# TensorE's order behind the first attention: a query half and a low-rank product between the transposes of batches 4 to 7

## The chip, the cores and the metric

One core of one Trainium2 chip runs the whole program. The metric is the device time of one execution in microseconds (us). Lower is better, and the time is given as the median of several executions.

## The reference, cut to what matters

The input x holds 8 batches of 128 rows and 512 columns. Four layers follow one another; each adds an attention block and then a feed-forward block to x, and each block begins with a layer norm. The change lies in layer 0, where the attention ends and the feed-forward block begins:

```python
x = x + _L0_xattn_ref(_layernorm(x), ctx_4096, ...)
x = x + _L0_ffn_ref(_layernorm(x), ...)

def _L0_ffn_ref(x, W_org, lora_down, lora_up, lora_keys, Wq):
    base = einsum('bsi,oi->bso', x, W_org)
    q = einsum('bi,ki->bk', x.mean(axis=1), Wq)
    coeffs = softmax(einsum('bk,ek->be', q, lora_keys) / sqrt(K))
    h = einsum('bsi,eir->bser', x, lora_down)
    delta = einsum('be,bser,ero->bso', coeffs, h, lora_up)
    return base + delta
```

There are 8 experts of rank 64, so `lora_down` is a matrix of 512 by 512. The mean over a batch's rows is taken behind the product with Wq.

## The kernel before, in words

**Data.** x stays in SBUF as `x` (128 partitions, 8 batches, 512 columns). A product in full precision is made of three matmuls, because both operands are kept as a high and a low part: high by high, high by low and low by high (`product`, lines 36 to 38). One product over 512 input columns with 512 moving columns is 4 chunks of 3, that is 12 matmuls. Two halves of four batches each (512 moving columns a half) cover the 1024 rows.

**The seam.** Each engine runs a list of instructions that is written out by hand, in order, and waits on semaphores. At the end of the attention, TensorE computes the last output product of the 8 batches (`last_out`, line 827, into banks 0 to 5, then 0 and 1 again). For each batch, VectorE adds it to x (`add_last`, line 1174) and takes the statistics (`spread`, lines 88 and 217). GpSimd makes the reciprocal root and the shift (`root`, lines 222 to 227), and ScalarE writes the normalised batch into `l0f_xn` (`scale`, line 235), which has four slots. TensorE transposes it with four matmuls (`turn_x` calls `turn`, line 242). ScalarE copies the bank as the high part (`high`, line 249), and VectorE subtracts to get the low part (`low`, line 254); both go to `l0f_xt`. The banks of the transposes are 6, 7, 2, 3, 4, 5, 6, 7 for batches 0 to 7. Batches 6 and 7 wait until the banks of batches 0 and 1 are read.

TensorE's list in the seam is: `last_out` 0 to 5, `turn_x` 0 and 1, `last_out(6)`, `turn_x` 2 and 3, `last_out(7)`, `turn_x` 4 to 7, then `L0Ffn.tensor`.

ScalarE's list behind the attention is: high parts and scalings alternately, ending in scale 4, scale 5, high 4, scale 6, high 5, scale 7, high 6, high 7. Then it splits the weights `w_org`, scales the query (line 345), takes the softmax's exponentials (line 347) and splits `w_up`. VectorE's ends in `add_last` 5 to 7, low 4 to 7, and then `L0Ffn.vector`.

**The feed-forward block.** `L0Ffn.tensor` starts with `query_half(0)`: 12 matmuls into bank 2, on the transposed batches 0 to 3. It waits for `xt_copied`, the count of low parts done. `low_rank(0)` is 12 matmuls into bank 0, also on batches 0 to 3; it waits until VectorE has read `last_out(6)` out of bank 0. `query_half(1)` into bank 3 and `low_rank(1)` into bank 1 need batches 4 to 7. Then follow the expert scores (line 381), `low_rank(2)`, the transposes of the coefficients, `low_rank` 3 to 7, and the output products with `w_org` and `w_up`, which wait for all split weights (`by_pool`). A barrier of all engines ends the block, and the attention of layer 1 starts behind it.

Of the kernel before, what the change touches and what calls it, by code (L numbers as in the profile page):

```python
# [13 lines left out]
B = 8  # L14
# [3 lines left out]
BH = B // 2  # L18
# [6 lines left out]
def wait(eng, sem, value):  # L25

    if not (isinstance(value, int) and value <= 0):
        eng.wait_ge(sem, value)


def product(pe, out, lhs, rhs, start, stop):


    if len(lhs) == 1:
        return pe.matmul(out, lhs[0], rhs[0], start=start, stop=stop)  # L35
    pe.matmul(out, lhs[0], rhs[0], start=start, stop=False)  # L36
    pe.matmul(out, lhs[0], rhs[1], start=False, stop=False)  # L37
    return pe.matmul(out, lhs[1], rhs[0], start=False, stop=stop)  # L38
# [6 lines left out]
class Core:  # L45
# [50 lines left out]
    def sem(self, name):  # L96
        handle = self.nc.alloc_semaphore(name=name)
        self.held.append(handle)
        return handle
# [168 lines left out]
class L0Ffn:  # L268
# [80 lines left out]
        for n in range(5, 8):  # L349
            self.high(act, n)  # L350

    def tensor(self, pe, added, first_added):
        core, bank, xt, h, ring = self.core, self.core.bank, self.xt, self.h, self.RING
        w_q, w_down, w_org, w_up = self.w_q, self.w_down, self.w_org, self.w_up

        def query_half(half):
            pe.wait_ge(core.xt_copied, B * self.norm.n + (half + 1) * BH)
            for c in range(DC):
                mm = product(pe, bank[2 + half][:, :], [w_q[s][:, c, :] for s in range(2)],
                             [xt[s][:, c, half * HALF:(half + 1) * HALF] for s in range(2)], c == 0, c == DC - 1)  # L360
            mm.then_inc(self.query_full, 1)

        def low_rank(n):
            j, half = n // 2, n % 2
            wait(pe, self.ring_drained, n - 3)
            for c in range(DC):
                mm = product(pe, bank[ring[n % 4]][:, :], [w_down[s][:, c, j * P:(j + 1) * P] for s in range(2)],
                             [xt[s][:, c, half * HALF:(half + 1) * HALF] for s in range(2)], c == 0, c == DC - 1)
            mm.then_inc(self.ring_full, 1)

        pe.wait_ge(self.by_pool, 1)
        query_half(0)
        pe.wait_ge(self.by_pool, 3)
        pe.wait_ge(added, first_added + 6)
        low_rank(0)
        query_half(1)
        pe.wait_ge(added, first_added + 7)
        low_rank(1)
        pe.wait_ge(self.keys_loaded, 16)
        pe.wait_ge(self.query_done, 1)  # L380
        product(pe, bank[3][0:B, 0:self.E], [self.query[:, :]], [self.keys[:, :]], True, True).then_inc(self.scores_full, 1)
        low_rank(2)
        pe.wait_ge(self.coef_done, 1)
        for j in range(self.EC):
            mm = product(pe, bank[2][:, j * B:(j + 1) * B],
                         [self.coef[:, 2 * j:2 * j + 2, :].rearrange("b e r -> b (e r)")],
                         [core.ident[0:B, 0:B]], True, True)
        mm.then_inc(self.coef_full, 1)
        for n in range(3, 8):
            low_rank(n)  # L390
        pe.wait_ge(self.by_pool, 7)
        for b in range(B):
            part = slice(b * P, (b + 1) * P)
            wait(pe, self.ring_drained, 8 + b - 3)
            for c in range(DC):
                product(pe, bank[ring[b % 4]][:, :], [xt[s][:, c, part] for s in range(2)],
                        [w_org[s][:, c, :] for s in range(2)], c == 0, False)
            if b == 0:
                pe.wait_ge(self.ring_drained, 8)
            for j in range(self.EC):  # L400
                mm = product(pe, bank[ring[b % 4]][:, :], [h[s][:, j, part] for s in range(2)],
                             [w_up[s][:, j, :] for s in range(2)], False, j == self.EC - 1)
            mm.then_inc(self.ring_full, 1)
# [45 lines left out]
def l0_layer(core, dram):  # L449
# [4 lines left out]
    with ExitStack() as ctx:  # L454
# [4 lines left out]
        with ExitStack() as later:  # L459
            ffn = L0Ffn(core, dram, later)  # L460
# [39 lines left out]
        ring_full, ring_drained = sem("ring_full"), sem("ring_drained")  # L500
# [24 lines left out]
        ADDED = OUT_LAST + 1  # L525
# [11 lines left out]
        with nc.Block() as block:  # L537
# [154 lines left out]
            def _(pe):  # L692
# [149 lines left out]
                def last_out(b):  # L842
                    pe.wait_ge(h_drained, 2 * LAST + b // BH + 1)
                    if b >= 6:
                        pe.wait_ge(ring_drained, ADDED + b - 6)
                        out_of_head(b, 0)
                    out_of_head(b, 1).then_inc(ring_full, 1)

                def turn_x(b):
                    if 2 <= b < 6:  # L850
                        pe.wait_ge(ring_drained, ADDED + b)
                    if b >= 6:
                        pe.wait_ge(core.xt_copied, B + b - 5)
                    ffn.norm.turn(pe, b)
# [6 lines left out]
                turn_x(2)  # L861
                turn_x(3)
                last_out(7)
                for b in range(BH, B):
                    turn_x(b)
                ffn.tensor(pe, ring_drained, ADDED)

            @block.scalar
            def _(act):
# [2004 lines left out]
```

## Time and profile before

| | |
|---|---|
| median of 3 executions | 1924.56 us (1923.71 to 1925.32) |
| the profiled execution's own time | 1925.09 us |
| its span, from the first to the last instruction | 1923.4 us |
| TensorE busy | 1822.1 us, 95% of the span |
| VectorE busy | 1357.4 us, 71% |
| ScalarE busy | 616.3 us, 32% |
| GpSimd busy | 613.0 us, 32% |
| mean granted TensorE clock | 0.978 of full speed |

The span is read from the trace; 1.7 us of the execution's own time lie around it. All times in the rows below count from the span's start. A row of the timeline has a start, a duration, the engine (PE is TensorE, DVE is VectorE, ACT is ScalarE, POOL is GpSimd), the line, and what is written from what; in square brackets stand the idle time of the engine ahead of the instruction and what ended it. Matmuls are pipelined: one of 512 columns shows 0.39 us, and the next starts 0.23 us after it.

### The profile page before, as it was taken

Reading aid. Unit: us, or ns where it says so; the run is one execution under the profiler, and the core shown is the slowest. Engines: PE = TensorE matmul, PEld = TensorE weight load, DVE = VectorE, ACT = ScalarE, POOL = GpSimd, SP = SyncE. Lnnn points to the kernel's source line nnn. Section 1 sums busy time; section 2 is a strip of 40 time slices with the busy share of each in tenths; the row PEclk is TensorE's granted clock in tenths of the full one; section 3 lists DMA queues with packets and bytes.
Section 4 is the critical chain, followed back from the end, with each engine's and each line's share of the span. In section 5 each row is a group of like instructions: output and inputs, shape, how many; then the busy total and the mean of one; then the engine's idle time right before and its main releaser. Section 6 shows DMA issues by size and latency. Waiting matters only on the chain. (4 is left out here: it accounts for less than half of the span.)

```text
span 1923.4 us, 28949 instructions
## 1 busy us (share of the span) xinstructions
PE 1822.1 (95%) x10418; PEld 1541.8 (80%) x10418; DVE 1357.4 (71%) x2786; ACT 616.3 (32%) x1720; POOL 613.0 (32%) x328
## 2 busy tenths in 40 slices
PE   7999999999999999998999978879899999999996
PEld 6898888888888888886876645675878888888885
DVE  5666666666666666665448846788778888888876
ACT  4312222212222122223036633530343443333330
POOL 6522333233322233324050014434433333233320
PEclk9999999999999999999999988989999999999998
DMA  4100111111110011120010011010111110010101
GB/s 169 61 20 33 49 50 48 50 48 50 48 50 34 16 48 48 51 75 22 1 44 1 1 51 58 23 61 1 45 34 34 34 42 33 22 44 33 33 12 55
DMA packets 29878, 78.43 MB, mean 41 GB/s; under 512 B 3856, under 2 KB 10704, under 8 KB 29424
## 3 DMA queue, kind: packets, MB, share of 16 engines
q1 hardware_dynamic: 29808, 77.50, 12.0%
q8 instruction: 44, 0.72, 0.2%
q14 instruction: 26, 0.21, 0.0%
HBM read 75.39 MB, written 2.10 MB: 40 GB/s over the span
## 5 line engine op out<-in xcount | busy, mean ns | idle before, releaser
L623 POOL TENSOR_TENSOR l0x_comb<-l0x_neg,l0x_bias 128x1024 f32<-128x1024 f32 x32 | 76.5, 2392 | 428.5 <-DVE l0x_probs L990 305.2
L888 ACT ACTIVATE l0x_probs_t<-bank 128x512 f32<-128x512 f32 x32 | 19.1, 598 | 541.6 <-PE bank L739 541.6
L2503 POOL TENSOR_TENSOR l3x_q<-l3x_q,l3x_cross 128x512 f32<-128x512 f32 x64 | 89.8, 1408 | 199.8 <-DVE l3x_q L1692 199.8
L38 PE MATMUL bank<-l0x_w_v_hi,ctx_lo 128*128 128x256 f32 x512 | 144.9, 283 | 0.0
L37 PE MATMUL bank<-l0x_w_v_lo,ctx_hi 128*128 128x256 f32 x512 | 144.9, 283 | 0.0
L36 PE MATMUL bank<-l0x_w_v_hi,ctx_hi 128*128 128x256 f32 x512 | 144.9, 283 | 0.0
L874 ACT ACTIVATE l0x_probs<-l0x_probs,l0x_top 128x129 f32<-128x129 f32 x256 | 99.4, 390 | 61.1 <-DVE l0x_top L994 61.1
L2634 ACT ACTIVATE l3x_probs<-l3x_probs,l3x_top 128x128 f32<-128x128 f32 x256 | 99.1, 389 | 37.5 <-DVE l3x_top L2703 37.4
L615 POOL TENSOR_TENSOR l0x_w_qk_lo<-l0x_raw_qk,l0x_w_qk_hi 128x1024 fp32r<-128x1024 f32 x31 | 75.2, 2425 | 110.0 <-ACT l0x_w_qk_hi L881 110.0
L36 PE MATMUL bank<-l3x_qin_hi,l3x_w_q_hi 128*128 128x512 f32 x256 | 106.0, 414 | 3.1 <-PEq L121 3.1
L36 PE MATMUL bank<-l0x_qin_hi,l0x_w_qk_hi 128*128 128x512 f32 x256 | 105.4, 412 | 3.1 <-DVE l0x_qin_lo L1125 1.6
L36 PE MATMUL bank<-ctx_hi,l0x_w_qk_hi 128*128 128x512 f32 x256 | 100.7, 393 | 7.9 <-DVE ctx_lo L1101 7.9
L1026 DVE TENSOR_TENSOR x<-x,bank 128x512 f32<-128x512 f32 x120 | 82.1, 684 | 33.2 <-PE bank L38 33.2
L36 PE MATMUL bank<-l3x_w_o_hi,l3x_heads_hi 128*128 128x512 f32 x256 | 99.8, 390 | 1.5 <-issue 1.5
L37 PE MATMUL bank<-ctx_lo,l0x_w_qk_hi 128*128 128x512 f32 x256 | 100.6, 393 | 0.0
L37 PE MATMUL bank<-l3x_qin_lo,l3x_w_q_hi 128*128 128x512 f32 x256 | 100.5, 393 | 0.0
L38 PE MATMUL bank<-ctx_hi,l0x_w_qk_lo 128*128 128x512 f32 x256 | 100.5, 392 | 0.0
L38 PE MATMUL bank<-l3x_qin_hi,l3x_w_q_lo 128*128 128x512 f32 x256 | 100.4, 392 | 0.0
L38 PE MATMUL bank<-l0x_qin_hi,l0x_w_qk_lo 128*128 128x512 f32 x256 | 100.0, 391 | 0.0
L37 PE MATMUL bank<-l0x_qin_lo,l0x_w_qk_hi 128*128 128x512 f32 x256 | 99.9, 390 | 0.0
L38 PE MATMUL bank<-l3x_w_o_hi,l3x_heads_lo 128*128 128x512 f32 x256 | 99.6, 389 | 0.0
L37 PE MATMUL bank<-l3x_w_o_lo,l3x_heads_hi 128*128 128x512 f32 x256 | 99.6, 389 | 0.0
(467 smaller groups left out, 5235.1 us busy)
## 6 DMA issues: line engine op xcount, KB each, us to landing
l0x_raw_qk<-L_qk_dram SPq DMA_DIRECT2D x31, 512.0 KB, 4.7
l0x_raw_v<-L_v_dram SPq DMA_DIRECT2D x16, 512.0 KB, 5.4
l0x_raw_o<-L_o_dram SPq DMA_DIRECT2D x16, 512.0 KB, 5.2
l3x_raw<-L_q_dram SPq DMA_DIRECT2D x16, 512.0 KB, 3.5
l3x_raw<-L_o_dram SPq DMA_DIRECT2D x16, 512.0 KB, 3.5
kv_raw<-L_kv_dram SPq DMA_DIRECT2D x8, 512.0 KB, 3.5
l0x_ctx_raw<-ctx_t_dram SPq DMA_DIRECT2D x4, 512.0 KB, 6.2
x<-x_dram SPq DMA_DIRECT2D x8, 256.0 KB, 7.8
```

The lines of the kernel that those rows point to most:

```text
L36: pe.matmul(out, lhs[0], rhs[0], start=start, stop=False)
L37: pe.matmul(out, lhs[0], rhs[1], start=False, stop=False)
L38: return pe.matmul(out, lhs[1], rhs[0], start=False, stop=stop)
L615: pool.tensor_tensor(f(w[1]), f(raw), as_f32(f(w[0])), ALU.subtract).then_inc(ready, 1)
L623: pool.tensor_tensor(comb[:, :, :], neg[:, :, :], bias[:, j:j + 1, :].to_broadcast([P, B, P]), ALU.add).then_inc(comb_ready, 1)
L874: act.activation(probs[j][:, b, :], probs[j][:, b, :], ACT.Exp, bias=top[:, b:b + 1], accum_out=row_sum[:, b:b + 1]).then_inc(exp_done, 1)
L888: act.activation(probs_t[:, 0:BH, :], bank[6][:, :].rearrange("p (b n) -> p b n", b=BH), ACT.Copy).then_inc(t_act, 1)
L1026: dve.tensor_tensor(x[:, b, :], x[:, b, :], bank[b % 4][:, :], ALU.add).then_inc(ring_drained, 1)
L2503: pool.tensor_tensor(dst[:, part], dst[:, part], cross[n][:, :], ALU.add).then_inc(rotated, 1)
L2634: act.activation(probs[j % 2][:, b, :], probs[j % 2][:, b, :], ACT.Exp, bias=top[:, b:b + 1], accum_out=row_sum[:, b:b + 1]).then_inc(exp_ ...
```

## The change: two products move ahead of transposes

`query_half(0)` moves from behind the transposes of batches 4 to 7 to a place ahead of them. `low_rank(0)` moves to a place between the transposes of batches 5 and 6. No instruction is added or left out, no other engine's list changes, and each wait moves together with the product or the transpose that it belongs to.

```diff
-    def tensor(self, pe, added, first_added):
+    def tensor(self, pe, turn_x, added, first_added):
...
         pe.wait_ge(self.by_pool, 1)
         query_half(0)
+        turn_x(4)
+        turn_x(5)
         pe.wait_ge(self.by_pool, 3)
         pe.wait_ge(added, first_added + 6)
         low_rank(0)
+        turn_x(6)
+        turn_x(7)
         query_half(1)
         pe.wait_ge(added, first_added + 7)
         low_rank(1)
...
                 last_out(7)
-                for b in range(BH, B):
-                    turn_x(b)
-                ffn.tensor(pe, ring_drained, ADDED)
+                ffn.tensor(pe, turn_x, ring_drained, ADDED)
```

## Rows read from the trace of the kernel before

**Rows 1.** The page: busy time, share of the span and instructions by engine.

```profile
PE 1822.1 (95%) x10418; PEld 1541.8 (80%) x10418; DVE 1357.4 (71%) x2786; ACT 616.3 (32%) x1720; POOL 613.0 (32%) x328
```

**Rows 2.** Windows: stretch, its length, busy time by engine, granted clock, DMA.

```profile
884.00:892.00 8.00, 4.27 (x18) 3.25 (x19) 5.96 (x12) 4.88 (x8) 3.18 (x9) 0.68 0.01 2
892.00:960.00 68.00, 68.00 (x301) 55.84 (x300) 30.35 (x97) 5.55 (x9) 11.85 (x5) 0.99 0.05 16
```

**Rows 3.** Waits of TensorE: who waited for whom, total us, times, longest.

```profile
PE bank L242 <- ACT l0f_xn L235: 6.3, 7, 2.1
```

**Rows 4.** Timeline of TensorE, from the last output product to the second query half.

```profile
883.01 0.40 PE L827 MATMUL bank<-l0x_w_o_hi,l0x_heads_lo 128*128 128x512 f32 x1
884.79 0.63 PE L242 MATMUL bank<-ident,l0f_xn 128*128 128x128 f32 x4 [1.38 <-ACT l0f_xn L235]
887.50 1.09 PE L242 MATMUL bank<-ident,l0f_xn 128*128 128x128 f32 x4 [2.08 <-ACT l0f_xn L235]
...
890.53 1.09 PE L242 MATMUL bank<-ident,l0f_xn 128*128 128x128 f32 x4 [0.43 <-ACT l0f_xn L235]
891.27 0.78 PE L36 MATMUL bank<-l0f_xt_hi,l0f_w_q_hi 128*128 128x512 f32 x1
...
895.23 0.39 PE L36 MATMUL bank<-l0f_xt_hi,l0f_w_down_hi 128*128 128x512 f32 x1
...
897.95 0.39 PE L36 MATMUL bank<-l0f_xt_hi,l0f_w_q_hi 128*128 128x512 f32 x1
```

**Rows 5.** Timeline of VectorE: low parts 2 and 3, one add, low part 7.

```profile
882.38 1.25 DVE L254 TENSOR_TENSOR l0f_xt_lo<-bank,l0f_xt_hi 128x512 fp32r<-128x512 f32 x2
...
885.09 0.65 DVE L1174 TENSOR_TENSOR x<-x,bank 128x512 f32<-128x512 f32 x1
...
892.28 0.69 DVE L254 TENSOR_TENSOR l0f_xt_lo<-bank,l0f_xt_hi 128x512 fp32r<-128x512 f32 x1 [0.69 <-ACT l0f_xt_hi L249]
```

**Rows 6.** Timeline of ScalarE: scale 5, high 4, scale 7.

```profile
886.54 0.81 ACT L235 ACTIVATE l0f_xn<-x,shift,rstd 128x512 f32<-128x512 f32 x1 [1.90 <-POOL shift L227]
887.26 0.58 ACT L249 ACTIVATE l0f_xt_hi<-bank 128x512 fp32r<-128x512 f32 x1
...
889.57 0.81 ACT L235 ACTIVATE l0f_xn<-x,shift,rstd 128x512 f32<-128x512 f32 x1 [0.22 <-POOL shift L227]
```

**Rows 7.** Timeline of TensorE, earlier in the seam: transposes of batch 3, then last_out(7).

```profile
881.38 0.63 PE L242 MATMUL bank<-ident,l0f_xn 128*128 128x128 f32 x4 [0.63 <-ACT l0f_xn L235]
881.77 0.48 PE L827 MATMUL bank<-l0x_w_o_hi,l0x_heads_hi 128*128 128x512 f32 x1
```

**Rows 8.** Windows with a low granted clock, and one with a full one.

```profile
886.00:894.00 8.00, 5.64 (x19) 4.40 (x20) 4.75 (x9) 6.23 (x9) 3.24 (x9) 0.57 0.00 0
1009.00:1015.00 6.00, 5.96 (x34) 4.09 (x33) 5.76 (x6) 4.18 (x5) 0.00 (x0) 0.72 0.00 0
1166.00:1181.00 15.00, 14.57 (x61) 13.28 (x61) 12.73 (x33) 4.83 (x5) 13.60 (x8) 0.54 0.14 39
1322.00:1325.00 3.00, 3.00 (x8) 1.33 (x8) 2.93 (x5) 0.00 (x0) 0.40 (x1) 1.00 0.00 0
```

**Rows 9.** Timeline of TensorE: the first matmul behind two waits of other stages.

```profile
1008.83 0.50 PE L1353 MATMUL bank<-l1x_kd_hi,ctx_hi 64*128 64x512 f32 x2 [2.02 <-DVE l1x_probs L1522]
1321.79 3.67 PE L35 MATMUL bank<-l2f_w_base,l2f_xt 128*128 128x512 f32 x8 [2.51 <-DVE x L2361]
```

**Rows 10.** Timeline of all engines behind the seam, up to the barrier.

```profile
901.60 0.21 ACT L345 ACTIVATE l0f_query<-l0f_query_parts 128x8 f32<-128x8 f32 x1 [7.46 <-DVE l0f_query_parts L411]
903.49 0.20 PE L35 MATMUL bank<-l0f_keys,l0f_query 128*8 128x8 f32 x2
905.47 4.73 POOL L326 TENSOR_TENSOR l0f_w_up_lo<-l0f_raw,l0f_w_up_hi 128x1024 fp32r<-128x1024 f32 x2 [7.43 <-ACT l0f_w_up_hi L322]
921.28 0.39 PE L36 MATMUL bank<-l0f_w_org_hi,l0f_xt_hi 128*128 128x512 f32 x1
966.74 0.47 PE L36 MATMUL bank<-ctx_hi,l_wkv_hi 128*128 128x512 f32 x1 [1.78 <-PEq L537]
```

## The prediction, made before the change was run

> **What bounds the kernel now.** I read the page first: TensorE is busy in 95% of the span [rows 1], so a change in TensorE's order can only pay where TensorE stands idle. The windows name the place [rows 2]: from 884 to 892 us TensorE works 4.27 of 8.00 us and its clock falls to 0.68 of full speed, while from 892 to 960 it is busy in all 68.00 us. The reader should see two stages side by side: in the first TensorE waits, in the second nothing waits longer than TensorE takes. The list of TensorE's waits says for whom it waits in the first: the transposes (line 242) wait for ScalarE's normalised batches seven times, 6.3 us in all, 2.1 us the longest [rows 3].
>
> The timeline shows how the stretch runs [rows 4]. `last_out(7)` starts its sixth matmul at 883.01. The transposes of batches 4 to 7 then come one by one from 884.79 to 890.53, each behind a wait. `query_half(0)` starts at 891.27, `low_rank(0)` at 895.23 and `query_half(1)` at 897.95. The two products in the middle need batches 0 to 3 alone, and VectorE finished those batches' low parts at 882.38 + 1.25 = 883.63 [rows 5]. So about 6.7 us of work stand behind the transposes that could have run while TensorE waited for them.
>
> **The change part by part.**
>
> *What leaves the path.* From the start of `query_half(0)` to that of `query_half(1)`, TensorE spends 897.95 - 891.27 = 6.68 us [rows 4]. `low_rank(0)` takes 2.72 of them, 12 matmuls of 0.227 us. `query_half(0)` takes 3.96, the same 12 matmuls, because it starts at half clock: its first ones show 0.78 us and not 0.39. In the 8 us from 886 to 894 the mean clock is 0.57 [rows 8]; as the clock has two levels, 1.2 and 2.4 GHz, that is (1 - 0.57) × 8 / 0.5 = 6.9 us at the low one.
>
> *`query_half(0)` in its new place.* It starts when the last low part is seen, at 883.63 plus a handover of some 0.06, that is 883.7. Twelve matmuls at full clock take 2.72 us and the first of a row some 0.09 more (in `last_out(7)` the sixth matmul starts 883.01 - 881.77 = 1.24 us behind the first, where five steps of 0.23 are 1.15 [rows 4, 7]). It ends at 886.5. It lies wholly in time in which TensorE worked 0.63 us [rows 4].
>
> *`turn_x(4)` moves from 884.79 to 886.5.* Four transposes at full clock take 0.39 us until the next instruction starts and 0.63 until the last one ends [rows 7], so its bank is full at 887.1. Queued behind that on ScalarE is high 4, which now starts at 887.26 because scale 5 occupies ScalarE from 886.54 to 887.35 [rows 6]. The move lies under scale 5 with 0.1 to 0.2 us to spare, so I cost it at nothing; without that cover it would delay high 4 and scale 6 by as much.
>
> *`turn_x(5)` and `low_rank(0)`.* Batch 5 is scaled at 887.35, so its transposes start at 887.50 as now [rows 4, 6]. `low_rank(0)` waits for the add of batch 6, done at 885.09 + 0.65 = 885.74 [rows 5], and starts at 887.50 + 0.39 = 887.9. It runs 2.8 us, to 890.7.
>
> *`turn_x(6)` and `turn_x(7)`.* Here is the price. Batch 6, turned now between 887.50 and 890.53 [rows 4], is turned at 890.7. Batch 7, scaled at 889.57 + 0.81 = 890.38 [rows 6], is turned at 891.1 in place of 890.53. Both banks are full at 891.3 and 891.7. Behind them stand two high parts on ScalarE of 0.58 us each [rows 6], from 891.35 to about 892.5, and the low part of batch 7 on VectorE, 0.69 us [rows 5], until 893.2. `query_half(1)` then starts at 893.3.
>
> *The sum.* 897.95 - 893.3 = 4.65, and I take 4.6 us less. From the other side: 6.68 us leave the path, and the start at 891.27 becomes one at 893.3, a new wait of 2.0 us; 6.68 - 2.03 = 4.65. The lower bound for the new wait comes from the same chain without TensorE's delay: batch 7's low part ends now at 892.28 + 0.69 = 892.97 [rows 5], and no order of TensorE makes it earlier, so the gain cannot pass 897.95 - 893.03 = 4.9 us here. The upper bound of the cost hangs on the clock, next.
>
> *The clock behind the new wait.* TensorE now stands idle from 891.7 to 893.3, some 1.6 us by the ends of its matmuls. Whether the clock falls there the trace does not show, but it has two near rows [rows 8, 9]. Behind a wait of 2.02 us at 1008.83 the clock fell: from 1009 to 1015 its mean is 0.72, which is 0.28 × 6 / 0.5 = 3.4 us at half speed, or 1.7 us of work lost. Behind a longer wait, 2.51 us at 1321.79, it stayed full, 1.00 from 1322 to 1325. The new wait is shorter than both, and the 8 us ahead of it are dense but for some 0.5 us. I take no fall, and keep 1.7 us for the range.
>
> The Trainium skill bears on this, in "TensorE: Matmul & The Clock Gate", section "A second HAM failure mode: psum-queue depth-cycling". In my words: short idle spells between groups of matmuls can make the clock go back and forth although single matmuls look fast, and each return to full speed is paid for. By that rule the change, which puts short waits between groups, buys part of its gain back, and the sum would be 4.6 - 1.7 = 2.9 us; by the row at 1321.79 it would be 4.6. The trace is divided on it, one row each way.
>
> *Is the gain kept behind the seam?* TensorE is busy in all of 892 to 960 [rows 2], so whatever starts earlier ends earlier, if the helpers keep up. ScalarE's scaled query is ready at 901.60 + 0.21 = 901.81 and TensorE asks for it at 903.49 [rows 10]; both hang on `query_half(1)`, so 1.7 us of cover stay, less 0.2 for the later high 7. The last split weight is done at 905.47 + 4.73 = 910.20, and TensorE needs it at 921.28 [rows 10]; with TensorE 4.6 us earlier, at 916.7, 6.5 us of cover stay even if GpSimd gains nothing. No load sits on the moved instructions, and those of SP hang on the weight splits. The barrier at 966.74 holds TensorE 1.78 us [rows 10] and moves as a whole, since the next block's loads are issued behind it.
>
> **The rivals.**
>
> *The clock falls behind the new wait.* For it speaks the row at 1008.83, against it the row at 1321.79 and the shorter wait. Gain 2.9 us, time 1921.7 us. The rule of the Trainium skill's "TensorE: Matmul & The Clock Gate" that stands above speaks for it too.
>
> *The gain is hidden or given back.* A helper would have to be later than TensorE in the stage behind the seam by 4.6 us; the covers above (1.5 and 6.5 us) speak against it, and that no engine but TensorE is full from 892 to 960. Time 1924.6 us, no change.
>
> *Slower: a long stretch at half clock behind the new wait.* The place is `query_half(1)` and the low-rank products behind it. Each us at half clock costs 0.5, so 4.6 / 0.5 = 9.2 us of it eat the gain, and more makes the kernel slower. The trace has one such stretch: from 1166 to 1181 the mean is 0.54, that is 13.8 us at half clock [rows 8], though TensorE was busy 14.57 of 15.00 us. Here it would cost 6.9 and give 1924.6 - 4.6 + 6.9 = 1926.9 us. Against it: under the same dense products from 892 to 960 the mean is 0.99 [rows 2], some 1.4 us at half clock in 68.
>
> **How the numbers follow.** The sum stands against the profiled execution's own time, 1925.09 us (span 1923.4 and 1.7 around it): 1925.09 - 4.6 = 1920.5. That execution is 0.5 above the median of 1924.56, and against the median the sum gives 1920.0 us, which I predict. It is a gain of 0.24%. The smallest difference that a measurement of this kernel can tell from none is about 0.2%, 3.85 us, so the forecast lies just past it.
>
> Chances: forecast 0.60, clock falls 0.26, given back 0.09, slower 0.05. From executions that spread by 1.6 us, the forecast comes out past 0.2% some 85 times in 100 and the fallen clock some 15: faster 0.60 × 0.85 + 0.26 × 0.15 = 0.55. The same: the rest of both and nearly all of the case given back, 0.09 + 0.22 + 0.09 = 0.40. Slower: 0.05.
>
> The range runs from 1918.8 (the bound of 4.9 and 0.9 of spread below the median) to 1923.2 (the fallen clock's 1921.7 and 1.5 of spread). It leaves out the cases given back and slower and small tails, under 0.2 in all.
>
> **What the profile of the changed kernel would show.** `query_half(0)` starts some 0.3 to 0.5 us behind `last_out(7)` and takes 2.7 to 2.9 us with matmuls of 0.39; batch 4's high part starts at the end of scale 5; `low_rank(0)` stands between the transposes of batches 5 and 6; TensorE waits 1.5 to 2.0 us for the low part of batch 7; from the last output product to the start of `query_half(1)` it is 10.3 us where it was 14.9. The granted clock is 1.00 up to `query_half(1)`. The prediction is wrong if that distance shrinks by much less, if the clock falls below full speed behind the wait, or if TensorE shows a new wait between there and the barrier.

## The result, and the profile after

| | before | changed |
|---|---|---|
| median of 22 executions each | 1925.12 us (1922.46 to 1926.58) | 1920.77 us (1919.44 to 1924.19) |
| profiled span | 1923.4 us | 1918.2 us |

The ratio is 0.9981, with a 95% interval of 0.9974 to 0.9987: 3.7 us less, between 2.5 and 5.0; the two medians lie 4.35 us apart. The median of 1920.77 us lies inside the predicted range and 0.8 us above the predicted 1920.0. Whether the gain passes 0.2% the interval leaves open, as the prediction did.

The windows of the changed kernel answer to [rows 2]. The seam came 0.99 us later in this execution (the sixth matmul of `last_out(7)` starts at 884.00, against 883.01 in [rows 4]), so the stretches are moved by 1 us; the third window is the new wait.

```profile
885.00:893.00 8.00, 7.45 (x40) 5.92 (x39) 5.29 (x12) 4.70 (x8) 3.17 (x9) 1.00 0.01 2
893.00:961.00 68.00, 66.68 (x297) 54.84 (x298) 31.75 (x99) 5.84 (x9) 11.84 (x5) 1.00 0.06 16
892.00:895.00 3.00, 1.43 (x10) 1.10 (x9) 1.89 (x3) 2.65 (x4) 0.54 (x1) 1.00 0.00 0
```

In the eight microseconds of the seam TensorE now works 7.45 us where it worked 4.27, and its clock is 1.00 where it was 0.68. The wait has moved into the next stretch, and the clock stays full through it. The waits of TensorE answer to [rows 3] (who waited for whom, total us, times, longest):

```profile
PE bank L242 <- ACT l0f_xn L235: 2.3, 4, 0.8
PE bank L36 <- DVE l0f_xt_lo L254: 2.0, 2, 1.6
```

The transposes wait 2.3 us in place of 6.3. New are two waits for low parts: 0.38 ahead of `query_half(0)` and 1.57 ahead of `query_half(1)`. The timeline of TensorE shows both, beside [rows 4]:

```profile
884.00 0.40 PE L831 MATMUL bank<-l0x_w_o_hi,l0x_heads_lo 128*128 128x512 f32 x1
884.78 0.47 PE L36 MATMUL bank<-l0f_xt_hi,l0f_w_q_hi 128*128 128x512 f32 x1 [0.38 <-DVE l0f_xt_lo L254]
...
887.59 0.60 PE L242 MATMUL bank<-ident,l0f_xn 128*128 128x128 f32 x4
888.49 0.63 PE L242 MATMUL bank<-ident,l0f_xn 128*128 128x128 f32 x4 [0.30 <-ACT l0f_xn L235]
888.87 0.48 PE L36 MATMUL bank<-l0f_xt_hi,l0f_w_down_hi 128*128 128x512 f32 x1
...
891.71 1.03 PE L242 MATMUL bank<-ident,l0f_xn 128*128 128x128 f32 x8
894.32 0.50 PE L36 MATMUL bank<-l0f_xt_hi,l0f_w_q_hi 128*128 128x512 f32 x1 [1.57 <-DVE l0f_xt_lo L254]
```

The chain that ends the second wait is read on ScalarE (scale 5, high 4, scale 7, high 6 and 7), beside [rows 6], and on VectorE (low 2 and 3, low 6 and 7), beside [rows 5]:

```profile
887.53 0.81 ACT L235 ACTIVATE l0f_xn<-x,shift,rstd 128x512 f32<-128x512 f32 x1 [1.90 <-POOL shift L227]
888.25 0.57 ACT L249 ACTIVATE l0f_xt_hi<-bank 128x512 fp32r<-128x512 f32 x1
...
890.56 0.82 ACT L235 ACTIVATE l0f_xn<-x,shift,rstd 128x512 f32<-128x512 f32 x1 [0.22 <-POOL shift L227]
892.35 1.08 ACT L249 ACTIVATE l0f_xt_hi<-bank 128x512 fp32r<-128x512 f32 x2 [0.97 <-PE bank L242]
```

```profile
883.38 1.25 DVE L254 TENSOR_TENSOR l0f_xt_lo<-bank,l0f_xt_hi 128x512 fp32r<-128x512 f32 x2
...
892.98 1.29 DVE L254 TENSOR_TENSOR l0f_xt_lo<-bank,l0f_xt_hi 128x512 fp32r<-128x512 f32 x2 [1.91 <-ACT l0f_xt_hi L249]
```

Batch 7 was scaled at 891.38, but ScalarE stands idle until TensorE turns batches 6 and 7 behind `low_rank(0)`; the last low part ends at 894.27 and `query_half(1)` starts 0.05 later.

From the sixth matmul of `last_out(7)` to the start of `query_half(1)` it is 894.32 - 884.00 = 10.32 us, where it was 14.94. I call this the seam distance; it leaves out whatever shifts the whole execution. Behind it, the rows that answer to [rows 10] show that the gain is kept:

```profile
898.10 0.21 ACT L345 ACTIVATE l0f_query<-l0f_query_parts 128x8 f32<-128x8 f32 x1 [2.78 <-DVE l0f_query_parts L415]
...
899.99 0.20 PE L35 MATMUL bank<-l0f_keys,l0f_query 128*8 128x8 f32 x2
...
901.97 4.73 POOL L326 TENSOR_TENSOR l0f_w_up_lo<-l0f_raw,l0f_w_up_hi 128x1024 fp32r<-128x1024 f32 x2 [2.76 <-ACT l0f_w_up_hi L322]
...
917.78 0.39 PE L36 MATMUL bank<-l0f_w_org_hi,l0f_xt_hi 128*128 128x512 f32 x1
...
963.25 0.47 PE L36 MATMUL bank<-ctx_hi,l_wkv_hi 128*128 128x512 f32 x1 [1.78 <-PEq L541]
```

From `last_out(7)` to the barrier it was 966.74 - 883.01 = 83.73 us and is 963.25 - 884.00 = 79.25, that is 4.48 less. The profiled spans differ by 5.2 us; the rest, 0.99 more ahead of the seam and 1.7 less behind the barrier, comes from stages that the change does not touch. There the granted clock, the third number from the end of a window's row, differs from execution to execution. One such stage, 10 us from 1005 in the kernel before and 10 us from 1001 in the changed one:

```profile
1005.00:1015.00 10.00, 7.79 (x46) 5.38 (x46) 9.72 (x11) 4.46 (x5) 0.00 (x0) 0.83 0.00 0
```

```profile
1001.00:1011.00 10.00, 6.08 (x43) 4.08 (x44) 9.83 (x10) 3.98 (x4) 0.00 (x0) 1.00 0.00 0
```

The change is not what sets it: in the second profile of the changed kernel (below) the same stage, from 999.6 to 1009.6, shows 0.83 again. This is why the experiments below are read by their seam distance first, which two profiles of one kernel gave within 0.01 us, and by their times second, which spread by 2 to 6 us.

### The profile page after: what moved, and what is told of

Its sections match the earlier page's. It is cut to its first block and busy times, and to the rows that moved or that the text cites. A ratio compares the mean times of both kernels' runs of the same rounds, so it can differ in the third digit from the quotient of the medians.

```text
span 1918.2 us, 28949 instructions
## 1 busy us (share of the span) xinstructions
PE 1817.2 (95%) x10418; PEld 1537.7 (80%) x10418; DVE 1357.4 (71%) x2786; ACT 616.3 (32%) x1720; POOL 612.7 (32%) x328
```

## The experiments

The theory, "order and clock": each moved product is worth its length as long as TensorE would wait anyway, the chain of batch 7 sets the new start of `query_half(1)`, and part of the gain is that the clock no longer falls in the seam. The rivals: the gain is the order's alone; the new wait costs a fall of the clock in some executions; or the new wait has nothing to do with the chain of batch 7. The diffs are against the changed kernel, and `...` stands for lines left out.

**The changed kernel once more**, to set it beside the others.

> The changed kernel once more, beside the kernels it is compared with. Theory (order and clock): query_half(1) starts 10.3 us behind the sixth matmul of last_out(7), against 14.9 in the kernel before; the time is 4.0 to 4.6 us under the kernel before, and in about a third of the executions the clock falls behind the new wait, which costs some 1.7 us there. Rival (the wait is harmless): the same distance, 4.6 us under the kernel before, and the spread of the executions has nothing to do with the seam.

The seam distance is 10.33 us. The median is 1921.21 us against 1924.88 for the kernel before, ratio 0.9979 (0.9970 to 0.9988). By the ratio that is some 4.0 us less, the low end of what was expected. Around the new wait, with TensorE busy in 1.43 of 3.00 us here too, the clock stayed full:

```profile
891.00:894.00 3.00, 1.43 (x9) 1.01 (x7) 1.89 (x3) 2.91 (x4) 0.96 (x1) 1.00 0.00 0
```

**A filler in the new wait.** Six matmuls of 512 columns, the high parts of `w_q` by `xt`, whose results nobody reads. They go into bank 1, so they wait until VectorE has read `last_out(7)` out of it.

```diff
...
         turn_x(7)
+        pe.wait_ge(added, first_added + 7)
+        filler(6, 1)
         query_half(1)
```

> The changed kernel with six matmuls more, 1.45 us, whose result nobody reads, between the transposes of batch 7 and query_half(1), so that the new wait is not idle. Theory: the distance stays at 10.3 us, the clock cannot fall there, and the median is 0.5 us under the changed kernel's, with fewer executions in the upper group. Rival (the wait is harmless): the same median within 0.3 us and the same spread. If the six matmuls end behind the low part of batch 7, up to 0.3 us slower.

The row of TensorE at the start of `query_half(1)`:

```profile
892.97 0.50 PE L36 MATMUL bank<-l0f_xt_hi,l0f_w_q_hi 128*128 128x512 f32 x1 [0.20 <-DVE l0f_xt_lo L254]
```

TensorE now waits 0.20 us ahead of `query_half(1)` where it waited 1.57. The seam distance is 10.31 us, the median 1921.90, the ratio again 0.9979 (0.9970 to 0.9988). The expected 0.5 us did not come: the median is 0.7 us above that of the changed kernel's repeated run, which is less than either spreads. The filler bought nothing, so the rival "the wait is harmless" wins over my expectation that a third of the executions pay for a fall there. The two profiles without the filler show none either. That no execution at all has one is not shown, since the times alone cannot tell 0.5 us.

**A filler in the kernel before.** The old order, with 21 unread matmuls so that TensorE works where it waited.

```diff
...
+        pe.wait_ge(core.xt_copied, B * self.norm.n + BH)
+        filler(4, 2)
+        turn_x(4)
+        filler(9, 2)
+        turn_x(5)
+        filler(4, 2)
+        turn_x(6)
+        filler(4, 2)
+        turn_x(7)
         query_half(0)
-        turn_x(4)
-        turn_x(5)
...
         low_rank(0)
-        turn_x(6)
-        turn_x(7)
         query_half(1)
```

The wait in front holds the filler until the low parts of batches 0 to 3 are done.

> The order of the kernel before, with 21 matmuls whose result nobody reads ahead of and between the transposes of batches 4 to 7, so that TensorE is kept at work where it waited. Theory: the clock stays at 1.00 through the seam, query_half(0) takes 2.8 us in place of 3.96, and query_half(1) starts 13.5 us behind the sixth matmul of last_out(7) in place of 14.9; time 1.3 us under the kernel before, so that 1.3 of the gain of 4.6 is the clock's and 3.3 the order's. Rival (the gain is the order's alone): 14.9 us and the time of the kernel before.

The windows and the timeline of TensorE:

```profile
884.00:892.00 8.00, 7.99 (x42) 5.89 (x42) 6.13 (x13) 5.34 (x9) 3.18 (x9) 1.00 0.01 2
```

```profile
882.95 0.39 PE L840 MATMUL bank<-l0x_w_o_hi,l0x_heads_lo 128*128 128x512 f32 x1
...
890.50 0.63 PE L242 MATMUL bank<-ident,l0f_xn 128*128 128x128 f32 x4
890.88 0.48 PE L36 MATMUL bank<-l0f_xt_hi,l0f_w_q_hi 128*128 128x512 f32 x1
...
896.41 0.39 PE L36 MATMUL bank<-l0f_xt_hi,l0f_w_q_hi 128*128 128x512 f32 x1
```

The clock is 1.00, `query_half(0)` to `query_half(1)` takes 5.53 us in place of 6.68, and the transposes of batch 7 take 0.63 in place of 1.09. The seam distance is 13.46: 1.48 us of the 4.62 are the clock's, and the other 3.14 the order's. The time, 1924.99 us and a ratio of 0.9997 (0.9988 to 1.0006), is inconclusive: its interval holds both no change and the 1.48 us (0.9992). The trace settles how far the 1.48 us go: from `last_out(7)` to the barrier it is 965.20 - 882.95 = 82.25 us, where the kernel before has 83.73, so they are kept up to there.

**One part alone: the query half.**

```diff
         query_half(0)
         turn_x(4)
         turn_x(5)
+        turn_x(6)
+        turn_x(7)
...
         low_rank(0)
-        turn_x(6)
-        turn_x(7)
         query_half(1)
```

> query_half(0) alone moves; low_rank(0) stays behind the transposes of batch 7. Theory (each product is worth its length while TensorE would wait anyway, and the clock decides the rest): the transposes come as early as their scalings let them, low_rank(0) covers the chain of batch 7, so query_half(1) waits for nothing and starts 10.7 us behind the sixth matmul of last_out(7) if the clock stays full, up to 12.1 if it falls while TensorE does only transposes between 887 and 891. Rival (the two moves pay only together, by keeping the clock up): over 13 us.

The timeline of TensorE (`last_out(7)`, `low_rank(0)`, `query_half(1)`) and the clock:

```profile
884.28 0.40 PE L831 MATMUL bank<-l0x_w_o_hi,l0x_heads_lo 128*128 128x512 f32 x1
...
892.19 0.48 PE L36 MATMUL bank<-l0f_xt_hi,l0f_w_down_hi 128*128 128x512 f32 x1
...
895.03 0.39 PE L36 MATMUL bank<-l0f_xt_hi,l0f_w_q_hi 128*128 128x512 f32 x1
```

```profile
886.00:894.00 8.00, 5.96 (x34) 4.60 (x33) 6.17 (x13) 5.44 (x9) 3.18 (x9) 1.00 0.01 2
```

The distance is 895.03 - 884.28 = 10.75 us, a gain of 4.19 of the 4.62, and the rival (over 13 us) loses. The product's 2.72 us at full clock and the 1.48 us of the clock make 4.20; moving `low_rank(0)` as well adds 0.43. The reader should see that the last row of the timeline has no bracket: `query_half(1)` waits for nothing, as `low_rank(0)` covers the chain of batch 7.

**One part alone: the low-rank product.**

```diff
-        pe.wait_ge(self.by_pool, 1)
-        query_half(0)
         turn_x(4)
         turn_x(5)
...
         low_rank(0)
         turn_x(6)
         turn_x(7)
+        pe.wait_ge(self.by_pool, 1)
+        query_half(0)
         query_half(1)
```

> low_rank(0) alone moves, between the transposes of batches 5 and 6; query_half(0) stays behind the transposes of batch 7. Theory: the wait ahead of the transposes of batches 4 and 5 stays as in the kernel before, and with it the fall of the clock; query_half(1) starts 11.3 us behind the sixth matmul of last_out(7) if the clock stays full and 14.1 if low_rank(0) runs at half clock throughout. Rival (the order alone decides): 11.3 us at any clock.

The timeline of TensorE and the clock:

```profile
881.78 0.40 PE L831 MATMUL bank<-l0x_w_o_hi,l0x_heads_lo 128*128 128x512 f32 x1
883.57 0.63 PE L242 MATMUL bank<-ident,l0f_xn 128*128 128x128 f32 x4 [1.39 <-ACT l0f_xn L235]
886.28 1.08 PE L242 MATMUL bank<-ident,l0f_xn 128*128 128x128 f32 x4 [2.08 <-ACT l0f_xn L235]
887.01 0.78 PE L36 MATMUL bank<-l0f_xt_hi,l0f_w_down_hi 128*128 128x512 f32 x1
...
895.52 0.39 PE L36 MATMUL bank<-l0f_xt_hi,l0f_w_q_hi 128*128 128x512 f32 x1
```

```profile
885.00:893.00 8.00, 6.72 (x25) 5.62 (x26) 3.15 (x7) 3.87 (x6) 2.39 (x7) 0.60 0.01 2
```

The distance is 13.74 us, a gain of 1.20. Both waits of the kernel before are back, and the clock falls: a mean of 0.60 over 8 us is 6.4 us at the lower level. `low_rank(0)` runs in it from 887.01 to 891.90, 4.89 us for 2.72 us of work. So the rival, 11.3 us at any clock, loses. The two parts alone give 4.19 and 1.20, which is more than their 4.62 together: with both moved, `query_half(1)` waits 1.57 us for the chain of batch 7, a wait that neither of these two timelines shows.

**Both products ahead of all four transposes.**

```diff
         query_half(0)
+        low_rank(0)
         turn_x(4)
         turn_x(5)
...
-        low_rank(0)
         turn_x(6)
         turn_x(7)
         query_half(1)
```

> Both products stand ahead of the transposes of batches 4 to 7. Theory: ScalarE's high part of batch 4 loses its cover under scale 5 and starts 2.7 us later, and scale 6, high 5, scale 7 queue behind it; query_half(1) starts 11.7 us behind the sixth matmul of last_out(7), 1.4 us later than in the changed kernel, though the same two products have left the path. Rival (where the products stand between the transposes does not matter): 10.3 us.

The timeline of TensorE, and that of ScalarE (scale 5, high 4, scale 6):

```profile
882.17 0.40 PE L831 MATMUL bank<-l0x_w_o_hi,l0x_heads_lo 128*128 128x512 f32 x1
...
893.80 0.50 PE L36 MATMUL bank<-l0f_xt_hi,l0f_w_q_hi 128*128 128x512 f32 x1 [1.41 <-DVE l0f_xt_lo L254]
```

```profile
885.69 0.82 ACT L235 ACTIVATE l0f_xn<-x,shift,rstd 128x512 f32<-128x512 f32 x1 [1.90 <-POOL shift L227]
889.14 0.60 ACT L249 ACTIVATE l0f_xt_hi<-bank 128x512 fp32r<-128x512 f32 x1 [2.63 <-PE bank L242]
889.63 0.80 ACT L235 ACTIVATE l0f_xn<-x,shift,rstd 128x512 f32<-128x512 f32 x1
```

High 4 starts 3.45 us behind scale 5 where it was 0.72, and scale 6 queues behind it. The distance is 893.80 - 882.17 = 11.63 us, 1.31 worse than the changed kernel, though the same two products left the path; the granted clock was 1.00 from 883 to 894 here, so the clock is not the reason. So the cover that I named for `turn_x(4)` is real: pushed out from under scale 5, the transposes set the end.

**`low_rank(0)` cut in two.** Of its four chunks of three matmuls, two stand ahead of the transposes of batches 6 and 7 and two behind them.

```diff
...
-        low_rank(0)
+        low_rank(0, range(0, 2))
         turn_x(6)
         turn_x(7)
+        low_rank(0, range(2, DC))
         query_half(1)
```

> low_rank(0) is cut in two: 6 of its 12 matmuls ahead of the transposes of batches 6 and 7, 6 behind them. Theory: the transposes come 1.4 us earlier, batch 7's by 0.6 (it then waits for its scaling), and the second six fill most of the wait, so query_half(1) starts 9.6 us behind the sixth matmul of last_out(7) in place of 10.3, and TensorE waits 0.3 us for the low part of batch 7 in place of 1.6. Time 0.7 us under the changed kernel if the clock never falls there, 1.2 under it if the fall is what a third of its executions pay. Rival (batch 7's chain is not what sets the start of query_half(1)): 10.3 us and no difference.

The timeline of TensorE and of VectorE (low 7):

```profile
880.79 0.39 PE L833 MATMUL bank<-l0x_w_o_hi,l0x_heads_lo 128*128 128x512 f32 x1
...
888.33 0.63 PE L242 MATMUL bank<-ident,l0f_xn 128*128 128x128 f32 x4 [0.58 <-ACT l0f_xn L235]
888.71 0.48 PE L36 MATMUL bank<-l0f_xt_hi,l0f_w_down_hi 128*128 128x512 f32 x1
...
890.37 0.51 PE L36 MATMUL bank<-l0f_xt_hi,l0f_w_q_hi 128*128 128x512 f32 x1
```

```profile
889.62 0.69 DVE L254 TENSOR_TENSOR l0f_xt_lo<-bank,l0f_xt_hi 128x512 fp32r<-128x512 f32 x1 [0.23 <-ACT l0f_xt_hi L249]
```

The distance is 9.58 us, 0.74 under the changed kernel. Batch 7 is turned as soon as it is scaled, its low part ends at 890.31, and `query_half(1)` starts 0.06 later. The median is 1920.12 us, ratio 0.9970 (0.9958 to 0.9981). Run again, for its time:

> The kernel with low_rank(0) cut in two, once more, for its time: 9.6 us from the sixth matmul of last_out(7) to query_half(1), and 4.5 to 5.5 us, 0.23 to 0.29%, under the kernel before. If only the disturbance by other stages had made it look faster, 0.20%.

The distance is 9.57 us, the median 1919.80 against 1924.52, ratio 0.9976 (0.9967 to 0.9985), that is 0.24% and inside the expected 0.23 to 0.29, though the interval holds the rival's 0.20 too. Both intervals lie below 1. They overlap with those of the changed kernel, so by time alone it is not shown to be the faster of the two; by the seam it is, by 0.74 us, and the 0.74 us are kept up to the barrier.

| kernel | seam distance, us | `last_out(7)` to the barrier, us | ratio to the kernel before |
|---|---|---|---|
| before | 14.94 | 83.73 | 1 |
| before with filler | 13.46 | 82.25 | 0.9997 (0.9988 to 1.0006) |
| low-rank product alone | 13.74 | 82.53 | not timed |
| both ahead of the transposes | 11.63 | 80.57 | not timed |
| query half alone | 10.75 | 79.54 | not timed |
| changed | 10.32, 10.33 | 79.25, 79.25 | 0.9981 (0.9974 to 0.9987), 0.9979 (0.9970 to 0.9988) |
| changed with filler | 10.31 | 79.24 | 0.9979 (0.9970 to 0.9988) |
| low-rank product cut in two | 9.58, 9.57 | 78.51, 78.50 | 0.9970 (0.9958 to 0.9981), 0.9976 (0.9967 to 0.9985) |

The gains reach the barrier whole where `query_half(1)` follows another product without a wait, and all but 0.14 or 0.15 us of them where its first matmul shows 0.50 or 0.51 us behind a gap. The three that were not timed were profiled, with one execution each (1922.53, 1920.11 and 1922.00 us in the order of the table), which is too few to compare times that spread by 4 us.

## Why the prediction was right, and where its steps were off

- **What leaves the path.** Predicted 14.9 to 10.3 us for the seam distance, measured 14.94 to 10.32. Each start came within 0.1 us of its forecast, once the 0.99 us by which this execution was later are taken off: `query_half(0)` 883.79 (883.7), `turn_x(5)` 887.50 (887.50), `low_rank(0)` 887.88 (887.9), `turn_x(6)` 890.72 (890.7), `query_half(1)` 893.33 (893.3).
- **The cover of `turn_x(4)`.** High 4 starts 0.72 us behind scale 5's start, as before. The experiment with both products ahead shows what the loss of that cover costs.
- **The price, the later transposes of batches 6 and 7.** Predicted as a wait of 1.6 us, measured as 1.57. The cut product shows that it comes from `low_rank(0)` standing ahead of them, since with half of it there the wait is all but gone.
- **The bound of 4.9 us was wrong.** That no order of TensorE makes batch 7's low part earlier does not hold. The cut product gains 14.94 - 9.58 = 5.4 us. The bound took the chain from rows in which the transposes of batch 7 ran at half clock, 1.09 us [rows 4]; at full clock they take 0.63, and the chain ends 0.46 us sooner. The sum itself used the full-clock row and is not touched by it.
- **The clock.** No fall behind the new wait, as taken; the rival of 1921.7 us did not come about in a profile. The Trainium skill ("TensorE: Matmul & The Clock Gate", section "A second HAM failure mode: psum-queue depth-cycling") tells of a kernel in which short idle spells of TensorE between groups of matmuls made the clock go back and forth. At the new wait the trace does not agree: the clock was 1.00 across 1.57 us, in two profiles. In the old seam, with waits of 1.38 and 2.08 us, it did fall. The half clock of the old seam, 3.96 - 2.72 = 1.2 us in `query_half(0)` by its rows, cost 1.48 us when it was taken out by itself: 6.68 - 5.53 = 1.15 in the two products, and 0.33 in the transposes ahead of them.
- **Kept behind the seam.** Nearly. The term that the sum left out: `query_half(1)` now starts behind a wait, its first matmul is 0.50 us long and not 0.39, and from its start to the expert scores it is 5.67 us where it was 5.54. So 4.48 of 4.62 us reach the barrier. The covers held: the scaled query was ready 1.68 us before it was asked for (1.5 predicted), and the last split weight 11.1 us (6.5 or more predicted), because the weights' splitting moved forward with the exponentials. No new wait of TensorE stands in between.
- **The time.** The ratio's 3.7 us is less than the 4.48 that reach the barrier, but its interval of 2.5 to 5.0 holds them, and so does the repeated run's of 2.3 to 5.8. Whether the missing 0.8 us is more than the spread of the other stages stays open. That the time came as near as 0.8 us is in part luck: a single execution moves by more, and the 1924.56 us that the forecast started from became 1925.12 with more executions. The chances of 0.55 for faster and 0.40 for the same by 0.2% were near to even, and the outcome lies on that line.

## What to carry to other kernels

When an engine waits several times for single pieces of a chain, look in its own list for work that already has its inputs, and put it into the waits in portions that end when the next piece comes; a portion that is longer than the wait delays the chain, as `low_rank(0)` did until it was cut in two. On TensorE the work put into the waits paid twice here, since the clock used to fall there: 3.1 us for the order and 1.5 for the clock. Read such a change by a distance between two instructions of the trace, since the time of the whole execution moves by as much as the gain for other reasons.

## What the runs showed of the hardware that was not expected

The clock was more patient than I thought: it stayed at 2.4 GHz with TensorE busy in 5.96 of 8.00 us and only transposes for some four of them (the query half alone), and across an idle spell of 1.57 us (the changed kernel), and it fell with two waits of 1.39 and 2.08 us around one group of transposes (the low-rank product alone). A run of matmuls behind a wait starts slower than one behind another product: in the changed kernel the first shows 0.47 to 0.50 us and the second starts 0.31 to 0.34 behind it, where inside a run the step is 0.23. It is not the wait alone: `low_rank(0)`, behind transposes and without a wait, starts with 0.48 us and a step of 0.32. And executions of one kernel differ by 2 to 6 us with the same instructions. One source was seen: in a stage far from the change the clock was 1.00 in one profile of the changed kernel and 0.83 in the other. That this makes up the whole spread is not shown.
